# Copies of the q and k chunks placed by where each chunk ends, and the first head pair's projections moved among the last expert pairs

### What does this kernel compute?

```python
def reference(x, Wq, Wk, Wv, Wo, ...):        # x: 8 x 2048 x 2048 float32
    xn = layernorm(x)
    return x + attention(xn, Wq, Wk, Wv, Wo) + moe(xn, ...)

def attention(xn, Wq, Wk, Wv, Wo):            # 32 heads of 64
    q, k, v = (split_heads(xn @ W.T) for W in (Wq, Wk, Wv))
    z = q @ k.T / 8
    mask = tril(ones, k=-1)
    lom = where(mask, -softplus(z), 0)
    s = flip(cumsum(flip(lom))) - lom         # sum over the later keys
    att = where(mask, exp(log_sigmoid(z) + s), 0)
    return merge_heads(att @ v) @ Wo.T

def moe(xn, ...):                             # 32 experts, 4 for each token, rank 128
    rg, ru = xn @ Rg.T, xn @ Ru.T
    y = sum over the 4 chosen e of  w_e * ((silu(rg @ Ug_e.T @ Cg_e.T) * (ru @ Uu_e.T @ Cu_e.T)) @ Rd.T @ Ud_e.T @ Cd_e.T)
    return y + shared expert (the same form, twice as wide)
```

### Which lines change?

Three things are changed.

- Placement: a chunk's copy stands in the very half slot in which its last four matmuls do. If that is the first half of a group, ScalarE copies, between its `e` and its `y`; if it is the second, VectorE does, ahead of its multiplication `att`. From head pair 2 on, all projections lie one half slot earlier.
- The first head pair: its weights are loaded as soon as the last v piece is computed, into the place of `wv`, and its 32 pieces go through PE one per tick from tick 264 of the expert stage on, through the bank of the v pieces. The v pieces are spaced 2 ticks apart and not 9/4. Its chunks are copied by the two engines in turn. `vtok` of the first two head pairs is loaded then, too. Buffers are laid out anew for this.
- The stage change: PE, ACT and DVE wait for the expert results to be computed, no longer for their stores. The 80 additions to `out` by DMA begin behind `wk` of head pair 1, three behind each weight load and no longer five behind each pair of loads.

```diff
     per = len(groups) // NHC
-    slots, done = {}, {}
+    slots, copies, by_vector = {}, {}, [c % 2 == 1 for c in range(NCHUNK)]
     for hp in range(1, NHC):
         for c in range(NCHUNK):
             for part in range(4):
-                s = 5 * c + part
+                s = 5 * c + part - (hp > 1)
                 slots[(hp - 1) * per + s // 2, s % 2] = (hp, c, part)
-            s = 5 * c + 4
-            done[(hp - 1) * per + s // 2, s % 2] = hp * NCHUNK + c
-    return groups, slots, done
+            copies[(hp - 1) * per + s // 2, s % 2] = hp * NCHUNK + c
+            by_vector.append(s % 2 == 1)
+    return groups, slots, copies, by_vector
 
 
 GAP = 10
...
         put(start["S", 3] - 1 + n * 3 // 8, 4, ("V", NV0 + n // 4, n % 4))
     for n in range(128):
-        put(start["M", 0] - 1 + n * 9 // 4, 4, ("V", 2 * NV0 + n // 4, n % 4))
+        put(start["M", 0] - 1 + 2 * n, 4, ("V", 2 * NV0 + n // 4, n % 4))
+    for n in range(4 * NCHUNK):
+        put(start["M", 0] + 264 + n, 4, ("P", n // 4, n % 4))
...
     s_at = ExitStack()
+    t_w = [sb(n, [128, NHC * 128], BF16, s_at) for n in ("wq", "wk")]
+    t_vtok = [sb(f"vtok{i}", [128, NHC * 128], BF16, s_at) for i in range(2)]
     t_oF = sb("oF", [128, NHC * S], BF16, s_at)
     t_wo[0] = sb("wo0", [128, NHC * QT], BF16, s_at)
     s_a2 = ExitStack()
-    t_w = [sb(n, [128, NHC * 128], BF16, s_a2) for n in ("wq", "wk")]
-    t_q = [sb(f"q{i}", [128, S], BF16, s_a2) for i in range(2)]
-    t_k = [sb(f"k{i}", [128, S], BF16, s_a2) for i in range(2)]
-    t_vtok = [sb(f"vtok{i}", [128, NHC * 128], BF16, s_a2) for i in range(2)]
+    t_q, t_k = [None, sb("q1", [128, S], BF16, s_a2)], [None, sb("k1", [128, S], BF16, s_a2)]
     t_e = [sb(f"e{i}", [128, 4 * QT], BF16, s_a2) for i in range(4)]
     t_p = sb("p", [128, 2 * QT], BF16, s_a2)
     t_sp = [sb(f"sp{i}", [128, 2 * QT], BF16, s_a2) for i in range(3)]
     t_y = [sb(f"y{i}", [128, 2 * QT], BF16, s_a2) for i in range(2)]
+    t_q[0], t_k[0] = sb("q0", [128, S], BF16, s_a2), sb("k0", [128, S], BF16, s_a2)
...
-    def feed_forward_done(eng):
+    def feed_forward_computed(eng):
 
         eng.wait_ge(s_vev, 64 - NV0)
         eng.wait_ge(s_rds, len(UNITS))
         for n in (max(ring) - 1, max(ring)):
             eng.wait_ge(*evicted(n))
+
+    def feed_forward_stored(eng):
...
+        def piece(hp, c, part):
+            n = hp * NCHUNK + c
+            i, nt = divmod(c, 4)
+            if part == 0:
+                if n == 0:
+                    pe.wait_ge(*v_copied(63))
+                else:
+                    pe.wait_ge(*chunk_copied(n - 1))
+                if nt == 0:
+                    pe.wait_ge(s_w[i], 16 * (hp + 1))
+            for hc in range(4 * part, 4 * part + 4):
+                mm = pe.matmul(chunk_bank(n), t_w[i][:, hc * 128:(hc + 1) * 128],
+                               t_xnF[:, hc * S + nt * QT: hc * S + (nt + 1) * QT],
+                               start=(hc == 0), stop=True, skip_group_check=(hc != 0))
+            if part == 3:
+                mm.then_inc(s_pf, 1)
...
             elif item[0] == "V":
                 v_piece(item[1], item[2])
-
-
-        def piece(hp, c, part):
-            n = hp * NCHUNK + c
-            i, nt = divmod(c, 4)
-            if part == 0:
-                if n:
-                    pe.wait_ge(*chunk_copied(n - 1))
-                if nt == 0:
-                    pe.wait_ge(s_w[i], 16 * (hp + 1))
-            for hc in range(4 * part, 4 * part + 4):
-                mm = pe.matmul(pq.ap(), t_w[i][:, hc * 128:(hc + 1) * 128],
-                               t_xnF[:, hc * S + nt * QT: hc * S + (nt + 1) * QT],
-                               start=(hc == 0), stop=True, skip_group_check=(hc != 0))
-            if part == 3:
-                mm.then_inc(s_pf, 1)
+            elif item[0] == "P":
+                piece(0, item[1], item[2])
...
-        feed_forward_done(pe)
-        for c in range(NCHUNK):
-            for part in range(4):
-                piece(0, c, part)
+        feed_forward_computed(pe)
         z(0)
...
+            elif item[0] == "P" and item[2] == 3 and not copied_by_vector(item[1]):
+                copy_chunk(act, item[1])
 
 
         def e_of(k):
...
-        for n in range(NCHUNK):
-            if not copied_by_vector(n):
-                copy_chunk(act, n)
+        feed_forward_computed(act)
         for k in range(K + 2):
             if k < K:
                 e_of(k)
+            if (k, 0) in copies:
+                copy_chunk(act, copies[k, 0])
             if k >= 2:
                 y_of(k - 2)
-            if (k, 0) in done and not copied_by_vector(done[k, 0]):
-                copy_chunk(act, done[k, 0])
             if 1 <= k <= K:
                 ln_of(k - 1)
-            if (k, 1) in done and not copied_by_vector(done[k, 1]):
-                copy_chunk(act, done[k, 1])
...
                 act.wait_ge(s_ost[tc % 3], 16 * (tc // 3))
             act.activation(t_ost[tc % 3][:, ft * QT:(ft + 1) * QT], bank[n % 4], AF.Copy).then_inc(s_oea, 1)
 
+    def chunk_bank(n):
+
+        return bank[V_BANK] if n < NCHUNK else pq.ap()
+
     def copied_by_vector(n):
 
-        return n % NCHUNK in BY_VECTOR
+        return chunk_by_vector[n]
 
     def chunk_copied(n):
...
-        for c in range(NCHUNK):
-            if copied_by_vector(c):
-                copy_chunk(v, c)
+        feed_forward_computed(v)
         for k in range(K + 3):
             if k < K:
                 n = weigh(k, n)
-            if (k, 0) in done and copied_by_vector(done[k, 0]):
-                copy_chunk(v, done[k, 0])
+            if (k, 1) in copies:
+                copy_chunk(v, copies[k, 1])
             if 2 <= k < K + 2:
                 att(k - 2)
-            if (k, 1) in done and copied_by_vector(done[k, 1]):
-                copy_chunk(v, done[k, 1])
             if k >= 3 and groups[k - 3][2] == 0:
+                if groups[k - 3][0] == 0 and groups[k - 3][1] == 0:
+                    feed_forward_stored(v)
                 close(k - 3)
...
+            if item[0] == "V" and item[2] == 3 and item[1] == 63:
+                g.wait_ge(s_vf, 64)
+                for i, name in enumerate(("WqT", "WkT")):
+                    g.dma_start(t_w[i][:], dr[name][0:128, :]).then_inc(s_w[i], 16)
...
-        feed_forward_done(g)
         passes = [dx] + [d_y[k * S:(k + 1) * S, :] for k in range(4)]
         nacc = 0
-        for hp in range(NHC):
+        for hp in range(1, NHC):
             for i, name in enumerate(("WqT", "WkT")):
-                if hp:
-                    g.wait_ge(s_pf, (hp - 1) * NCHUNK + 4 * i + 4)
+                g.wait_ge(s_pf, (hp - 1) * NCHUNK + 4 * i + 4)
                 g.dma_start(t_w[i][:], dr[name][hp * 128:(hp + 1) * 128, :]).then_inc(s_w[i], 16)
-            for _ in range(5):
-                a, r = divmod(nacc, NT)
-                if r == 0 and a:
-                    g.wait_ge(s_acc[(a - 1) % 2], 16 * NT * ((a - 1) // 2 + 1))
-                g.dma_start(dout[r * 128:(r + 1) * 128, :], passes[a][r * 128:(r + 1) * 128, :],
-                            accum_op=ALU.add, max_dma_last_dim=8192).then_inc(s_acc[a % 2], 16)
-                nacc += 1
-            if hp == 1:
+                if hp == 1 and i == 0:
+                    continue
+                if hp == 1:
+                    feed_forward_stored(g)
+                for _ in range(3):
+                    if nacc == 5 * NT:
+                        break
+                    a, r = divmod(nacc, NT)
+                    if r == 0 and a:
+                        g.wait_ge(s_acc[(a - 1) % 2], 16 * NT * ((a - 1) // 2 + 1))
+                    g.dma_start(dout[r * 128:(r + 1) * 128, :], passes[a][r * 128:(r + 1) * 128, :],
+                                accum_op=ALU.add, max_dma_last_dim=8192).then_inc(s_acc[a % 2], 16)
+                    nacc += 1
+            if hp == 2:
                 load_wo(g, 0)
...
     def sync_program(sp):
+        def load_vtok(hp):
+            for t in range(2):
+                sp.dma_start(t_vtok[hp % 2][:].rearrange("p (g t f) -> p g t f", g=8, t=2)[:, :, t, :],
+                             d_v[:, hp * 128:(hp + 1) * 128].rearrange("(g p t) f -> p g t f", p=128, t=2)[:, :, t, :]
+                             ).then_inc(s_vt[hp % 2], 16)
+
         def store_v(n):
             ft, m = divmod(n, 16)
             sp.wait_ge(*v_copied(n))
...
                     load_slots(i + 2)
             if item[0] == "V" and item[2] == 3:
                 store_v(item[1])
-        feed_forward_done(sp)
-        for hp in range(NHC):
-            if hp >= 2:
-                sp.wait_ge(s_o, PER * (hp - 1))
-            for t in range(2):
-                sp.dma_start(t_vtok[hp % 2][:].rearrange("p (g t f) -> p g t f", g=8, t=2)[:, :, t, :],
-                             d_v[:, hp * 128:(hp + 1) * 128].rearrange("(g p t) f -> p g t f", p=128, t=2)[:, :, t, :]
```

(32 more changed lines are left out.)

### What did one profiled run look like?

One profiled execution on the slowest core, in us unless ns is written; L12 is line 12 of the kernel. 1 busy time (PEld: TensorE's weight loads), 2 busy tenths in 40 slices (PEclk: granted clock), 3 DMA queues, 4 the chain that ended last, 5 costly groups with the idle time before them and its releaser, 6 DMA issues.

```text
span 2814.2 us, 42559 instructions; the slowest of 8 cores (2766.5 to 2814.2 us)
## 1 busy us (share of the span) xinstructions
PE 2139.8 (76%) x12324; PEld 930.1 (33%) x12324; DVE 1692.1 (60%) x2754; ACT 1642.6 (58%) x1916; POOL 478.6 (17%) x536
## 2 busy tenths in 40 slices
PE   2887847777577775588878778777787888767997
PEld 2533324444344442122222222222222222212443
DVE  3645424544355551578878888778878878785000
ACT  2624314555455552577878778777877778785000
POOL 2024212444344441000000000000000000000000
PEclk8999979999899998889999999899988999989999
DMA  9644367976868896975576556755576556751444
GB/s 214 238 73 138 112 126 207 214 179 167 180 171 194 210 230 131 115 93 77 76 98 68 76 65 86 98 62 66 68 98 82 63 71 78 91 90 16 75 75 75
DMA packets 129404, 326.71 MB, mean 116 GB/s; under 512 B 64088, under 2 KB 84856, under 8 KB 103440
## 3 DMA queue, kind: packets, MB, share of 16 engines
q0 software_dynamic: 65568, 260.86, 56.0%
q1 hardware_dynamic: 63616, 63.12, 7.6%
HBM read 452.47 MB, written 237.14 MB: 245 GB/s over the span
## 4 chain that ended last, share of the span: by engine, by line
PE 44%; DVE 21%; issue 14%; ACT 10%; DMA 8%; another core or an unknown queue 1%; DVEq 1%; POOL 0%; ACTq 0%; SPq 0%; POOLq 0%
PE pq L684 8%; PE zp L778 8%; ACT e L856 6%; PE pL L498 5%; DVE e L1162 5%; PE po L742 4%; DVE e L1149 4%; PE zp L701 3%; DVE e L1144 3%; PE pL L726 2%; DVE p L1147 2%; DMA we<-WeT,widx 2%; PE pL L615 2%; DMA wq<-WqT 2%; PE pL L713 2%
## 5 line engine op out<-in xcount | busy, mean ns | idle before, releaser
L856 ACT ACTIVATE e<-zp 128x2048 bf16<-128x2048 f32 (+1 forms) x320 | 546.4, 1707 | 253.9 <-PE po L742 231.5
L1096 DVE TENSOR_TENSOR gu<-g,zp 128x512 bf16<-128x512 bf16 x376 | 244.9, 653 | 366.7 <-ACT g L832 259.6
L1162 DVE TENSOR_TENSOR e<-e,y 128x2048 bf16<-128x2048 bf16 (+1 forms) x320 | 355.5, 1111 | 2.8 <-ACT y L870 1.9
L832 ACT ACTIVATE g<-zp 128x512 bf16<-128x512 f32 x376 | 213.4, 569 | 237.2 <-PE zp L588 122.9
L684 PE MATMUL pq<-xnF,wq 128*128 128x512 bf16 x1024 | 287.0, 409 | 82.2 <-DVE q L912 39.2
L684 PE MATMUL pq<-xnF,wk 128*128 128x512 bf16 x1024 | 277.8, 398 | 90.2 <-DVE q L912 49.4
L870 ACT ACTIVATE y<-pL 128x1024 bf16<-128x1024 f32 (+1 forms) x320 | 300.8, 940 | 64.1 <-PE pL L713 63.5
L863 ACT ACTIVATE sp<-sp 128x1024 bf16<-128x1024 bf16 (+1 forms) x320 | 312.0, 975 | 1.0 <-DVE sp L1153 1.0
L701 PE MATMUL zp<-q,k 64*128 64x512 bf16 (+1 forms) x1280 | 196.7, 386 | 116.8 <-DVE k L919 74.5
L498 PE MATMUL pL<-wv,xnF 128*128 128x512 bf16 x896 | 231.1, 392 | 31.8 <-DMA wv<-WvT 17.3
L742 PE MATMUL po<-e,vtok 128*64 128x512 bf16 (+1 forms) x1280 | 202.6, 396 | 53.8 <-DVE e L1162 49.1
(11 more groups left out here) (175 smaller groups left out, 2746.5 us busy)
## 6 DMA issues: line engine op xcount, KB each, us to landing
out<-scr_y POOLq DMA_DIRECT2D x64, 1024.0 KB, 31.0
yst<-x SPq DMA_DIRECT2D x16, 1024.0 KB, 6.0
out<-yst SPq DMA_DIRECT2D x16, 1024.0 KB
out<-x POOLq DMA_DIRECT2D x16, 1024.0 KB, 44.6
out<-ost POOLq DMA_DIRECT2D x16, 1024.0 KB, 8.6
wv<-WvT POOLq DMA_DIRECT2D x4, 2048.0 KB
scr_v<-vst SPq DMA_DIRECT2D x64, 128.0 KB
vtok<-scr_v SPq DMA_DIRECT2D x32, 256.0 KB, 40.2
```

The source lines that it names most:

```text
L856: act.activation(t_e[k % 4][:].rearrange("p (x q) -> p x q", x=4)[:, :, c0:], zp.ap().rearrange("p (x q) -> p x q", x=4)[:, :, c0:], AF.Ex ...
L1096: v.tensor_tensor(t_gu[k % 4][:, 0:W], t_g[k % 4][:, 0:W], bank[U_BANK[k % 2]][:, 0:W], op=ALU.mult).then_inc(s_gu, 1)
L1162: v.tensor_tensor(e, e, y, op=ALU.mult).then_inc(s_att, 1)
```

### What were the times without the change?

| what | value |
|---|---|
| time, median of 3 runs | 2862.68 us (2813.24 to 2867.28) |
| profiled execution, its time | 2815.82 us |
| its span, slowest core | 2814.2 us (cores 2766.5 to 2814.2) |
| PE busy | 2139.8 us, 76% of the span |
| DVE busy | 1692.1 us, 60% |
| ACT busy | 1642.6 us, 58% |
| POOL busy | 478.6 us, 17% |
| mean granted TensorE clock, die 0 / die 1 | 0.916 / 0.917 |

### What was expected?

VectorE's 72 us of work was taken to keep a head pair from coming much under 78 us. From 2815 us, less 30 at the joint and 105 in attention, the sum was 2680 us; it said 2695 us, between 2630 and 2765.

### Faster or slower?

The kernel now needs 5.4% less time.

The changed kernel takes 2668.07 us (median of 4 runs, 2641.77 to 2721.74); four runs of the kernel before give 2837.96 us (2809.47 to 2867.28). The ratio is 0.9459 with a 95% interval of 0.9307 to 0.9611: faster, by 5.4%. The span of the profiled execution went from 2814.2 to 2657.0 us, by 157.2 us. Both pages show core 3, so its times can be laid side by side.

What follows compares the result with a forecast made beforehand.

Steps and rivals of the forecast that it cites:

- Most of those waits should go: In attention, most of PE's 182 us of waits for DVE copies in 14 head pairs, 13 us in each, should go.
- the 7 us a head pair: In attention, a head pair was to take 82 us, 7 us less than some 89 us.
- its floor for VectorE: In attention, 89 us hold 72 us of DVE work, so a head pair can't come much under 78 us.
- 105 us: Gain expected in attention: 7 us in each head pair, times 15.
- The joint: Between expert stage and attention: 74 us less 27 us and 17 us, so 30 us given back.
- 27 for the first head pair's projections in the expert stage: Expert stage: the 32 pieces moved there were taken as nearly additive, eight times 3.61 us, some 27 us.
- 17 for one load of weights: At the joint: `wq` of head pair 1, still asked for only behind the last expert result, costs some 17 us.
- The other side: ScalarE's early copy delays suffix sums and exps, new loads delay expert gathers: 2890 us; chance 0.02 for slower by over 2%.

### Why was the prediction right, and which steps missed?

**Main cause.** The kernel is 5.4% faster because in attention TensorE no longer waits for VectorE's copies of the q and k chunks. Of 157.2 us in the profiled span, 137.7 lie in the 16 head pairs (89.0 us each before, 80.4 after, on average). The new placement alone, put into the kernel before with nothing else changed, brings that stretch from 1423.5 to 1286.4 us; the whole change brings it to 1285.8.

**Why the copies were late.** A copy by VectorE began 4.3 us after its chunk's last matmuls, since VectorE first made a whole group's weights and the multiplication `att`, and the next chunk stood ahead of the next scores, so the scores waited too. Now it begins 0.7 us after them. The parts of the placement work together. Moving VectorE's copies ahead of `att` and nothing else gave 27.6 us. Giving VectorE the chunks that end in a group's second half, which also puts its copies ahead of `att`, but a half slot after the chunk's end, gave 44.7 us. With each copy in the very half slot in which its chunk ends the stretch was 149.5 us shorter, even without the projections a half slot earlier. That last shift was no part of the gain: without it the stretch was 1274.0 us, 11.8 us shorter than with it.

**"Most of those waits should go" was right; the 7 us a head pair were in part luck.** Waits for copies fell from 13.4 us in a head pair (162.7 us in 12.1) to 0.9 us (12.3 in 13.4). Other waits of PE, for the exps `e`, for `sp` and `y` behind them, for `att` and for the copy of `po` to `oF`, rose from 4.3 to 12.5 us. PE's busy time fell from 71.0 to 66.8 us. So 12.5 - 8.1 + 4.2 = 8.6 us a head pair. The prediction took 7 of the 13 us, as its floor for VectorE allowed 11 at most and each copy now waits for matmuls just issued; it had neither the 8.1 us of other waits nor the 4.2 us of busy time, and these two pull opposite ways. In all it had 105 us and the runs 137.7. It counted 15 head pairs, and rightly: the last one, which has no projections, gained nothing (85.7 us before and 87.3 after, from its first exp to the output projection), so that the others gained some 9 us each.

**The term left out: the clock.** The 4.2 us of busy time weren't in the sum. In the kernel before, the granted clock was 0.50, the lower of the two levels (1.2 and 2.4 GHz), for 6.7 us around the end of a wait of 4.88 us for a copy, and four projection matmuls took 1.76 us there and 1.03 us otherwise. The granted clock rose from 0.91 to 0.97 over attention as the waits of some 2.5 to 5 us went. It did not rise where they were only shortened: with VectorE's copies moved ahead of `att` alone the waits were about 1 us shorter each but stayed, the granted clock was 0.90, and PE's busy time in the stretch rose by 20.3 us. The Trainium skill, "TensorE: Matmul & The Clock Gate", section "HAM oscillation — how this bites in real kernels", describes this: a burst of matmuls, a wait for data, and the next burst starts cold. The trace agrees (0.50 and 1.76 us behind the wait of 4.88 us), with copies in the place of loads.

**The step that failed: VectorE's work as the floor.** The prediction said that 72 us of VectorE work in 89 us keep a head pair from coming much under 78 us. The measured 80.4 us look like it, but with 8.2 us of that work left out in every head pair a head pair took 78.5 us, 1.9 us less (1.9 also by the medians over the cores). So VectorE's busy share of 91% was at most a small part of the limit. Nor did the prediction say how 72 us of work become a floor of 78. ScalarE in the changed kernel is busy for 941 of 1080 us and waits 136 us for TensorE (for scores, chunks and suffix sums), which leaves some 2 us; it and TensorE take turns on one buffer of scores. That this loop sets the pace is likely by these figures and not shown: how it divides the 80 us was not tried, and what does set the 80 us stays open.

**The joint: 19.5 us, not 30.** The prediction had 74 us at the joint, less 27 for the first head pair's projections in the expert stage, less 17 for one load of weights; eight times its 3.61 us is 29 and not 27. Both other terms were off, in opposite directions.

The joint itself shrank from 74.9 to 8.4 us, as `wq` of head pair 1 cost a wait of 6.16 us and not 17. What GpSimd issued, in the kernel before:

```profile
1084.88 4.32 POOL L1301 DMA_DIRECT2D out<-x  x5
1114.38 0.57 POOL L1296 DMA_DIRECT2D wq<-WqT  x1 [25.17 <-PE pq L684]
```

And after:

```profile
1128.56 0.62 POOL L1305 DMA_DIRECT2D wq<-WqT  x1
...
1130.69 2.58 POOL L1316 DMA_DIRECT2D out<-x  x3 [0.94 <-DMA scr_y<-yst,xt]
```

Before, five additions of 1 MB each to `out` were issued ahead of this load, and it was used 39 us after its issue (1114.38 to 1153.50); after, the additions stand behind it, and it was used after 5.4 us (1128.56 to 1134.00). The prediction didn't count this part of the change. No run tried it alone.

The expert stage grew by 47.1 us where 27 were put. PE's busy time up to the last expert matmul grew by 20.1 us (766.9 to 787.0), so the projections cost no more than their price; its idle time grew by 27.0. Of that, 17.2 us are a new wait for expert slots: four new loads of `vtok` took SyncE's queue 42.45 us to issue, and the slots' load stood behind them. With these loads put behind the slots' that wait was gone. PE's wait for `wv`, which the denser v pieces want earlier, is 22.7 us where it was 17.3. The rest is a balance of many small waits and was not traced.

**Why the total came close.** The prediction's sum, worked out from the profiled execution, was 2680 us, and the profiled execution of the changed kernel took 2658.5. Attention gave 33 us more than predicted and the joint 10.5 us less, so the misses partly cancel, and that is luck.

**The other side came in small part.** It was that ScalarE, with its copy ahead of `y`, waits for the chunk's matmuls and holds back suffix sums and exps by as much as the old waits cost, and that new loads delay the expert gathers. ScalarE does wait for these matmuls, 56.0 us in 13.4 head pairs (34.2 for q, 21.8 for k), 4 us in each. TensorE's waits for ScalarE's `e`, `sp` and `y` grew by 5.4 us a head pair, part of the 8.1 above, where 13 had been lost to copies; how much of the 5.4 comes from ScalarE's copies was not tried apart. The expert gathers didn't come later (TensorE waited 4.9 us for them where it was 9.6); it was the slots that did. The fear had a ground, though: where ScalarE's copy stood behind `ln` and VectorE's in a group's first half, scores waited 117.7 us for the exp (58 times, 2.0 us each) and the stretch was 73.5 us longer than in the changed kernel.

### What carries over to other kernels?

Where two engines hand over a single buffer, look not at how long the copy takes (0.69 us here) but at what stands ahead of it in its engine's order, and see that the producer has other work between the copy's start and its own next use of the buffer: one order alone was worth 28 us, the shares with it 45, and the whole placement about 140. A wait is worth more than its own length when it lets TensorE's clock fall, and shortening it may not be enough. And a busy share of 91% isn't yet a limit: leave some of that engine's work out and see whether the time follows.

### What did the runs show of the hardware?

- Issuing can be long. Four loads of 256 KB in runs of 256 bytes (`vtok`) held SyncE's queue for 42.45 us (27 to 38 us on the slowest core of four other runs with the loads in that place) and for 13.66 us when issued behind the expert slots' last load; the DMA engines' share was 1.0 in both windows, so their being full doesn't tell the two apart, and what does was not traced. A load behind them in the same program was issued only at their end. The Trainium skill, "DMA: Bandwidth & Descriptors", section "Issuing engines are not separate DMA queues", calls the time to initiate a DMA usually small relative to the DMA itself; the trace doesn't have these loads' own transfer time beside it, but 42.45 us of issuing was long enough to keep PE waiting for 17.2 us.
- The clock came back only where the waits went, not where they shrank. With waits of some 2.5 to 5 us for copies the granted clock over attention was 0.91, with the same waits about 1 us shorter 0.90, without them 0.97, for the same matmuls: 1119.6, 1139.9 and 1051.5 us busy.
- Leaving out 132 us of VectorE's work at a busy share of 91% shortened attention by 29 to 36 us.
